# Softmax of a windowed attention: exponentials by head with their sums on ScalarE, in place of one exponential and a sum on VectorE

## What was changed

ScalarE makes the exponentials of a half in eight instructions, one for each head (128 x 64), in place of one of 128 x 512. Each of them also writes the sum of its 64 results to that head's column of `rd`. VectorE's sum and its semaphore go, and the reciprocal waits for ScalarE. ScalarE now also waits until GpSimd has used the `rd` of two halves before. The lists of all five engines are in another order, and two pairs and one triple of letters change their meaning (`gates` and `weighted`, `up` and `gate`, the three kinds of loads). Of the lists only TensorE's string for one layer is shown here.

```diff
 # one layer of the tensor string
-    urvtruss.vrs..truwrvtsuwxv.yts.uwtzvuAvBC.wrxrwyr.wzxByArzCBrsArrtC
+    ru.vtsCru.rvr.struwrvtssuwxtvuyswtvzuvAB..Cwrrxwyr.wzxAyrBzCArsrtB
...
@@ -429,7 +429,7 @@
     s_newton, s_rnorm, s_unit = sem("s_rnorm_op"), sem("s_rnorm"), sem("s_unit")
     s_masks = sem("s_masks")
     s_smax, s_px = sem("s_smax"), sem("s_px")
-    s_sum, s_rd, s_pn, s_pt = sem("s_prob_sums"), sem("s_rd"), sem("s_pn"), sem("s_pt")
+    s_rd, s_pn, s_pt = sem("s_rd"), sem("s_pn"), sem("s_pt")
     s_pxT = [[sem(f"s_pxT_{k}_{s_}") for s_ in range(2)] for k in ("even", "odd")]
     s_v0z, s_v0 = sem("s_v0_zeros"), [sem("s_v0_even"), sem("s_v0_odd")]
     s_statsb, s_mvb, s_var, s_rstdb = (sem(f"s_{n}_b") for n in ("stats", "mv", "var", "rstd"))
@@ -891,8 +891,6 @@
             elif kind == "prob_sums":
                 n, = k
                 dve.wait_ge(s_px, n + 1)
-                engine.tensor_reduce(rd[:, n % 2, :], px[:, n % 2, :, :, :].rearrange("p b k j -> p k b j"), AX_XY, ALU.add).then_inc(s_sum, 1)
-                dve.wait_ge(s_sum, n + 1)
                 engine.reciprocal(rd[:, n % 2, :], rd[:, n % 2, :]).then_inc(s_rd, 1)
             elif kind == "blocks":
                 n, = k
@@ -1096,9 +1094,11 @@
                 n, = k
                 act.wait_ge(s_pt, n - 1)
                 act.wait_ge(*bank_p.empty("scores", n))
-                engine.activation(px[:, n % 2, :, :, :].rearrange("p b k j -> p k b j"),
-                                  sdiff[:, n % 2, :, :].rearrange("p k (j b) -> p k b j", b=2), ACT.Exp,
-                                  scale=8.0).then_inc(s_px, 1)
+                act.wait_ge(s_pn, n - 1)
+                for h_ in range(HU):
+                    m = engine.activation(px[:, n % 2, :, h_, :], sdiff[:, n % 2, h_, :].rearrange("p (j b) -> p b j", b=2), ACT.Exp,
+                                          scale=8.0, accum_out=rd[:, n % 2, h_:h_ + 1])
+                m.then_inc(s_px, 1)
             elif kind == "values":
                 n, = k
                 if n >= 2:
```

More of the change, by code:

```diff
@@ L123 @@
 KINDS = dict(
-    idle="a", mod="b", hT="c", ct="d", rope="e", v="f", pack="g", maxima="h", peaks="i", exps="j", gates="k",
-    weighted="l", divide="m", oT="n", proj="o", norm2="p", rT="q", heads="r", values="s", queries="t", keys="u",
-    scores="v", apply="w", product="x", token_major="y", feature_major="z", up="A", gate="B", down="C",
+    idle="a", mod="b", hT="c", ct="d", rope="e", v="f", pack="g", maxima="h", peaks="i", exps="j", weighted="k",
+    gates="l", divide="m", oT="n", proj="o", norm2="p", rT="q", heads="r", values="s", queries="t", keys="u",
+    scores="v", apply="w", product="x", token_major="y", feature_major="z", gate="A", up="B", down="C",
     write_out="D", norm="E", silu="F", normed="G", qk="H", parts="I", normed2="J", square_sums="K",
     prob_sums="L", blocks="M", statistics="N", scaled="O", outputs="P", tokens="Q", norms="R", fill="S",
-    tables="T", rotate="U", clear="V", norm_parts="W", unit="X", load_after="Y", load="Z", load_constants="0",
+    tables="T", rotate="U", clear="V", norm_parts="W", unit="X", load_constants="Y", load="Z", load_after="0",
     move="1",)
@@ L149 @@
     tensor=(
[L150 to L154, removed]
@@ L155 @@
-        ".uwtzvuAvBC.wxwy.wzxByAzCBACDDD"),
-    vector=(
[L157 to L161, removed]
+        "aaab.cadeefeaeeeaa.g..ggaghaha.giajh.gh.gahg..iahjahjahjikhjihjkjh.ihjkjh.ijhkhlmhjnk..ohijh..phjikjh..i"
@@ new lines @@
+        "hjihkjqjhkihjmjnkjoj.pkjijkj..qk..mno.prrr.qrrsrtru.vtsru.rvr.struwrvtssuwxtvuyswtvzuvAB..Cwrrxwyr.wzxAy"
+        "rBzCArsrtBru.vtsCru.rvr.struwrvtssuwxtvuyswtvzuvAB..Cwrrxwyr.wzxAyrBzCArsrtBru.vtsCru.rvr.struwrvtssuwxt"
+        "vuyswtvzuvAB..Cwrrxwyr.wzxAyrBzCArsrtBru.vtsCru.rvr.struwrvtssuwxtvuyswtvzuvAB..Cwrrxwyr.wzxAyrBzCArsrtB"
+        "ru.vtsCru.rvr.struwrvtssuwxtvuyswtvzuvAB..Cwrrxwyr.wzxAyrBzCArsrtBru.vtsCru.rvr.struwrvtssuwxtvuyswtvzuv"
+        "AB..Cwxwy.wzxAyBzCABDCDD"),
@@ new lines @@
+    vector=(
+        "EFGbeeefHeIeeHIhhhhihhhhhhhhihhihhhhhhihhihhhhihhhhmlhhohihhhhpihhhihhiJhhhimhhhopiJmoprKrJrKKKrKrrKvrKL"
+        "KrMvrKLrMKKKvrLMrxvNOLvMLvMBCLMrxNKOrrxKNKOBKCrKrBrKvrCKLKrMvrKLrMKKKvrLMrxvNOLvMLvMBCLMrxNKOrrxKNKOBKCr"
+        "KrBrKvrCKLKrMvrKLrMKKKvrLMrxvNOLvMLvMBCLMrxNKOrrxKNKOBKCrKrBrKvrCKLKrMvrKLrMKKKvrLMrxvNOLvMLvMBCLMrxNKOr"
+        "rxKNKOBKCrKrBrKvrCKLKrMvrKLrMKKKvrLMrxvNOLvMLvMBCLMrxNKOrrxKNKOBKCrKrBrKvrCKLKrMvrKLrMKKKvrLMrxvNOLvMLvM"
+        "BCLMxNDOxNOBCBDCD"),
@@ L162 @@
     scalar=(
[L163 to L166, removed]
+        "bcdIIgggggjjgggjjjjjjjjjjjjjjjjjPjjnjjjQjjjjjjjjqjjPjjjjnjjQjjjjjjjjqPnQrrrqrRrtrsurtvruRrrsvtruwrstRvsu"
@@ L167 @@
+        "wstuvwtszuvAvwrwrrwzArzRrAtrsurtvruRrrsvtruwrstRvsuwstuvwtszuvAvwrwrrwzArzRrAtrsurtvruRrrsvtruwrstRvsuws"
+        "tuvwtszuvAvwrwrrwzArzRrAtrsurtvruRrrsvtruwrstRvsuwstuvwtszuvAvwrwrrwzArzRrAtrsurtvruRrrsvtruwrstRvsuwstu"
+        "vwtszuvAvwrwrrwzArzRrAtrsurtvruRrrsvtruwrstRvsuwstuvwtszuvAvwwwzAzADDD"),
     gpsimd=(
-        "EpSTpTpUUsUVWsXXXUUXUULWXXULXUXUWLXXUNXUXLLLTNUUsNUWsXXXUUXUULWXXULXUXUWLXXUNXUXLLLTNUUsNUWsXXXUUXUULWXX"
-        "ULXUXUWLXXUNXUXLLLTNUUsNUWsXXXUUXUULWXXULXUXUWLXXUNXUXLLLTNUUsNUWsXXXUUXUULWXXULXUXUWLXXUNXUXLLLNUUsNUWs"
@@ L170 @@
-        "XXXUUXUULWXXULXUXUWLXXUNXUXLLLNN"),
+        "EpSpTpTUUUVssWXXUXUXUULWXXULXUUXWLXXUUXNXLLLTUNUNUssWXXUXUXUULWXXULXUUXWLXXUUXNXLLLTUNUNUssWXXUXUXUULWXX"
+        "ULXUUXWLXXUUXNXLLLTUNUNUssWXXUXUXUULWXXULXUUXWLXXUUXNXLLLTUNUNUssWXXUXUXUULWXXULXUUXWLXXUUXNXLLLUNUNUssW"
+        "XXUXUXUULWXXULXUUXWLXXUUXNXLLLNN"),
     sync=(
-        "YYYZ0ZZZZYYsZ1s1Zss1sZ11s1sZY1s1ss1sZ1Z1s1YYsZY1s1ss1sZ1Z1s1YYsZY1s1sYs1sZ1Z1s1YYsY1s1ss1s1Z1s1YYs1s1ss1"
+        "YZ00Z0Z0ZZ0s1s1s1s0sZ1Z1s1ZZs1s1s1s0sZ1Z1s100Zs1s1s1s0sZ1Z1s100Zs1s1s1s0sZ1Z1s1000Zs1s1s1ss11s100s1s1s1s"
```

## The program it belongs to

```python
def local_attention(q, k, v):            # window w = 32, keys of this window and the one before: 64 per query
    ...
    sim = jnp.einsum('bhwie,bhwje->bhwij', bq, bk2) * QK_SCALE      # QK_SCALE = 8
    sim = jnp.where(mask, -jnp.finfo(sim.dtype).max, sim)
    attn = jax.nn.softmax(sim, -1)
    out = jnp.einsum('bhwij,bhwje->bhwie', attn, bv2)

for i in range(DEPTH):                   # DEPTH = 6
    x = attn_layer(shift_tokens(x), Wqkv[i], q_scale[i], k_scale[i], Wo[i]) + x
    x = ffn_layer(shift_tokens(x), ln_g[i], ln_b[i], W1[i], b1[i], W2[i], b2[i]) + x
```

## The kernel as it stood

| | us |
|---|---|
| median of 3 runs | 465.59 (454.83 to 466.23) |
| profiled execution, its own time | 454.83 |
| its span, slowest core | 453.0 (cores 445.2 to 453.0) |
| TensorE busy | 410.2 (91%) |
| VectorE busy | 340.7 (75%) |
| ScalarE busy | 256.8 (57%) |
| GpSimd busy | 253.5 (56%) |

### Profiler output for the unedited kernel

How to read it: one execution, slowest core, us unless ns; L and a number is a source line. 1 busy time by engine, 2 the same in 40 slices (tenths; PEclk the granted TensorE clock), 3 DMA queues, 4 the chain that set the end, 5 groups by cost and what they waited for, 6 DMA issues and landing times.

```text
span 453.0 us, 15897 instructions; the slowest of 8 cores (445.2 to 453.0 us)
## 1 busy us (share of the span) xinstructions
PE 410.2 (91%) x6724; PEld 282.2 (62%) x6724; DVE 340.7 (75%) x720; ACT 256.8 (57%) x473; POOL 253.5 (56%) x326
## 2 busy tenths in 40 slices
PE   8989899978988999979999899997999989999884
PEld 4535667643566756757567675676756767567673
DVE  1444777657987799876998779987699877998734
ACT  1122557534658485673856748567385674856812
POOL 2000002228984588945789458894578954889500
PEclk9956999999999999999999999999999999999989
DMA  7990000001253204355043550455403334023220
GB/s 184 220 268 6 2 1 2 3 0 27 81 142 102 66 1 123 91 148 149 0 123 90 145 153 0 121 132 142 130 2 104 92 93 128 1 59 96 63 60 17
DMA packets 30658, 38.15 MB, mean 84 GB/s; under 512 B 4094, under 2 KB 22268, under 8 KB 30588
## 3 DMA queue, kind: packets, MB, share of 16 engines
q1 hardware_dynamic: 30012, 36.12, 29.8%
q10 hardware_dynamic: 576, 1.02, 1.2%
HBM read 18.84 MB, written 0.20 MB: 42 GB/s over the span
## 4 chain that ended last, share of the span: by engine, by line
PE 39%; DVE 23%; POOL 13%; SPq 7%; DMA 7%; issue 7%; ACT 3%; DVEq 0%; POOLq 0%; ACTq 0%
SPq L1286 6%; DMA pxT<-pt 6%; DVE turned L873 5%; PE psum L613 4%; PE psum L472 4%; POOL rotated L1217 4%; POOL rotated L1196 4%; PE psum L687 4%; PE psum L494 3%; PE psum L676 3%; DVE ssq L881 3%; DVE hid L937 2%; PE psum L660 2%; POOL px L1222 2%; PE psum L578 2%
## 5 line engine op out<-in xcount | busy, mean ns | idle before, releaser
L873 DVE TENSOR_TENSOR turned<-psum,tabs_l 128x512 f32<-128x512 f32 x144 | 91.2, 678 | 5.7 <-ACT sq L1067 5.1
L1196 POOL TENSOR_TENSOR rotated<-turned 128x512 f32<-128x512 f32 x72 | 91.1, 1271 | 2.4 <-DVE turned L873 2.4
L613 PE MATMUL psum<-wqkv,r_in 128*128 128x512 f32 x144 | 76.5, 620 | 2.0 <-DVE turned L873 1.4
L1217 POOL TENSOR_TENSOR rotated<-rotated,rnorm 128x512 f32<-128x512 f32 x72 | 74.1, 1041 | 1.0
L1222 POOL TENSOR_TENSOR px<-px,rd 128x512 f32<-128x512 f32 x36 | 37.8, 1049 | 40.8 <-DVE rd L896 40.8
L1067 ACT ACTIVATE sq<-psum 128x512 f32<-128x512 f32 x72 | 43.0, 598 | 24.6 <-PE psum L613 23.7
L676 PEld LDWEIGHTS psum<-pxT,v 64*64 64x64 f32 x2304 | 38.4, 134 | 19.5 <-issue 12.6
L676 PE MATMUL psum<-pxT,v 64*64 64x32 f32 x2304 | 43.7, 221 | 6.8 <-DMA pxT<-pt 6.5
L881 DVE TENSOR_REDUCE ssq<-sq 128x8 f32<-128x512 f32 x72 | 46.6, 674 | 1.0 <-ACT sq L1067 0.8
L1159 POOL TENSOR_TENSOR rstd_a<-var_a,halves_a 128x1 f32<-128x1 f32 x3 | 1.7, 551 | 80.0 <-DVE var_a L854 80.0
L971 ACT ACT_TABLE_LOAD x34 | 43.6, 1283 | 2.2 <-PEq L1408 1.7
(11 more groups left out here) (142 smaller groups left out, 742.3 us busy)
## 6 DMA issues: line engine op xcount, KB each, us to landing
wqkv<-in_wqkv SPq DMA_DIRECT2D x18, 512.0 KB, 4.8
pxT<-pt SPq DMA_DIRECT2D x144, 64.0 KB, 2.1
v<-v SPq DMA_DIRECT2D x36, 192.0 KB, 2.8
wo<-in_wo SPq DMA_DIRECT2D x6, 512.0 KB, 5.0
w<-in_w SPq DMA_DIRECT2D x6, 341.0 KB, 4.7
v<-v SPq DMA_DIRECT2D x24, 64.0 KB, 2.0
w<-in_w SPq DMA_DIRECT2D x6, 128.0 KB
rope<-in_rope SPq DMA_DIRECT2D x1, 512.0 KB, 8.1
```

What stands on the lines that cost most here:

```text
L613: engine.matmul(bank(h % 2), shifted(r_in, t), wqkv[:, i % 2, which, half * HU * DH:(half + 1) * HU * DH], start=True, stop=True).then_inc ...
L873: m = engine.tensor_tensor(turned_at(h % NROT, c), x_[:, :, :, c, :].broadcast_to([P, HU, 2, DH // 2]), tab[:, :, :, c, :].broadcast_to([P ...
L1196: engine.tensor_tensor(rotated[:, n % 4, which, :, :], parts[:, 0, :, :], parts[:, 1, :, :], ALU.add).then_inc(s_rot, 1)
L1217: engine.tensor_tensor(rotated[:, h // 2 % 4, which, :, :], rotated[:, h // 2 % 4, which, :, :], r_, ALU.mult).then_inc(s_unit, 1)
```

## A guess before measuring

No engine was taken as full; load on the fuller engines and softmax step length were to count. 465.6 + 12 (longer step) - 5 (VectorE's removed sums) = 472.6, about 473 us, range 455 to 492.

## On the chip

The kernel became slower: 477.49 us, median of 12 runs (468.87 to 503.83), against 465.59 us, median of 13 (451.04 to 485.42). The medians differ by 11.9 us, or 2.6%.

A forecast was written before the change was run, and what follows sets the result against it.

The forecast's parts named there:

- ScalarE becomes the cost, and the kernel slower: Six windowed-attention layers: added ScalarE work outweighs VectorE's saving; about 473 us, chance 0.56 of over 2% slower.
- Eight exponentials take 2.7 us per half with their sums, from a range of 2.1 to 3.9: ScalarE's softmax: eight 64-column Exps at 0.26 us, 2.1 us, plus sum readouts of nothing to 0.229 us each; 2.7 taken.
- ScalarE comes to 50 of 58 us, fuller than VectorE was: One layer's 58 us stretch: ScalarE gains 6 x 2.0 = 12 us on 37.83, delaying squares and copies out of PSUM.
- The softmax step grows by 1.3 us: Each half in the layers: Exp plus sum, 0.69 + 0.68 us, becomes 2.7 us, 1.3 us longer.
- A quarter of that growth lies on the path, 12 us in all: Softmax step in the layers: a quarter of 1.3 us counts, 0.33 us over 36 halves, adding 12 us.
- VectorE's relief gives back 5 us: VectorE's sums in the layers: of 36 x 0.68 = 24.5 us removed, 5 us returns where VectorE set the pace.
- The new order hides a part: Rebuilt step order: hides part of the 1.3 us longer softmax step, so only a quarter was counted on the path.
- The first attention stays as it is: First attention, outside the six layers: expected unchanged, with no time added or saved.

## Afterwards

### Why the prediction was right about the direction and too small in size

**The main cause of the slower time is that the eight small exponentials with their sums keep ScalarE 1.27 us longer per half (1.95 us against 0.68), and the copies and squares behind them reach TensorE and VectorE later.** A run shows it in which nothing else was changed: with the old softmax in the new order, and five spare exponentials with sums (1.22 us) behind each half's own, that nobody waits for, the six layers took 370.0 us, against 361.3 us without them and 373.6 us in the changed kernel. Of the 12.3 us that the new code costs in this order, net of what VectorE's relief gives back, the bare load reproduces 8.7. An estimated 2 to 4 of these come through TensorE's clock, which was at its lower level for 14.6 us of the layers instead of 7.2, as much as in the changed kernel (between cores of one execution, each us of it went with 0.3 to 0.55 us more in the layers). The remaining 3.6 us were not taken apart. A longer softmax step does not explain them: from the end of the subtraction to the reciprocal it takes 2.56 us in the changed kernel and 2.53 with the old code in the same order. With two of the five spare exponentials moved ahead of the half's own, that step became 0.13 us longer and the layers took 1.4 us more.

Point by point:

- *ScalarE becomes the cost, and the kernel slower.* The direction is right: ratio 1.0395 (1.0313 to 1.0476). Forecast was 7 us on 465.6, or 1.5%; measured were 12 us between the medians (477.5 and 465.6), and 4% by the ratio.
- *Eight exponentials take 2.7 us per half with their sums, from a range of 2.1 to 3.9.* Too high: 1.95 us, below the range. The single lengths were nearly right (0.26 us forecast, 0.248 measured; reading a sum 0.188), but neighbours overlap, and a pair starts every 0.245 us. An estimate that adds lengths of rows overstates a burst of small instructions. The Trainium skill, page "ScalarE: Activation LUTs", section "What ACT_TABLE_LOAD costs", gives an ACTIVATE with immediate scale and bias 186 ns + 0.833 ns per element and an overlap of about 93 ns between neighbours. By it an Exp of 64 columns is an estimated 239 ns, and the trace agrees (248); exponentials without sums would start every 146 ns, by the same estimate, where the run with the split alone had 165.
- *ScalarE comes to 50 of 58 us, fuller than VectorE was.* Wrong, from the same term: it came to 127.15 of 171 us, 74%, below the 85% that VectorE had before. The load cost 8.7 us all the same. Its place in the chain of waits went from none of the leading lines to 11.8% for the exponentials.
- *The softmax step grows by 1.3 us.* Wrong: from the end of the subtraction to the reciprocal it went from 2.01 to 2.56 us (mean of all halves), and the new order with the old code is at 2.53 already. There VectorE's sum stands behind other work of VectorE, and the eight exponentials take the place of that wait. The forecast also left out the hand-over to VectorE's sum (a third of a microsecond) and had the exponentials too long.
- *A quarter of that growth lies on the path, 12 us in all.* This is the step that failed in the mechanism. The length that the code adds in the new order is 0.03 us and not 1.3, and what costs is the load, which the prediction named beside it and gave no term of its own. That the 12 us lie near the 12.3 us of the new code is luck, the more so as the 12.3 us are net of VectorE's relief, where the forecast came to 7.
- *VectorE's relief gives back 5 us.* Too much, as far as the old order shows: with its sum left out altogether, and nothing added to ScalarE, it gained 2.5 us of layers (358.7 to 356.2), and that includes a shorter softmax step (2.01 to 1.32 us). In the new order this was not tried. The 85% busy engine was not what set the pace.
- *The new order hides a part.* Right, and larger than thought: the new code in the old order took 392.3 us in the layers and 1.0701 of the time before (1.0564 to 1.0838). The new order takes the code's cost down from 33.6 to 12.3 us. An estimated 9 to 16 of the 33.6 us come through TensorE's lower clock (36.6 us of the layers instead of 7.5, at 0.3 to 0.55 us each); in the new order it lasted 14.6 us.
- *The first attention stays as it is.* Wrong, and with the relief the step that made the size too small: its instructions are the same, but their order isn't. On a core with the same mean clock (0.983) in both the layers began at 91.6 us instead of 87.6. The old softmax in the new order shows the same (89.6 to 93.7 us), and with 2.6 us more in the layers that kernel was at 1.0153 of the time before (1.0093 to 1.0213). By the median of all cores in all executions the order costs 6.0 us (446.9 to 452.9) and the code 12.9 (to 465.8). So about a third of the loss comes from the order and two thirds from the exponentials.

The sum, then: 12.3 us for the new code in the layers, 2.6 for the order in the layers, and 2 to 4 for the order in the first attention, 17 to 19 us in all, against the 16.7 us by which the median core's span grew (449.5 to 466.2).

### What to carry to other kernels

Before work is moved from a full engine to an emptier one, ask what stands behind it in the new queue. Here 1.2 us per half on an engine that was 65% busy cost 8.7 us, while 0.68 us per half taken off one that was 85% busy brought 2.5 (in the other order). Before a longer step is priced, look whether the step waits for its engine's other work anyway: here the longer exponentials replaced a wait of VectorE's sum, and the step stayed as it was. Folding a reduction into an activation saves the reduction but may split the activation; the price is the pace of the small instructions, which is to be read from starts in a burst and not from their lengths. And an order of steps fits the durations it was laid for: the same code cost 34 us in one order and 12 in another, part of it by the clock that TensorE lost in its waits, so a change of code and a change of order have to be timed apart.

### What the runs showed of the hardware that was not expected

- An exponential whose sum is taken shows as two instructions, ACTIVATE of 248 ns and ACTIVATION_READ_ACCUMULATOR of 188 ns; back to back they start every 0.245 us, and without the reading every 0.165 us.
- TensorE was at the lower clock for 7.5 us of the layers in the kernel before, for 23.4 us with the exponentials split in the old order and for 36.6 us with their sums as well; in the new order it was 7.2 us with the old code and 14.6 us with the new. The stretch at the lower level came behind a wait of TensorE (busy 0.36 us of the 2 before one of them).
- TensorE's granted clock also fell in the first attention. In the profiled executions of the old order it did so between 20 and 60 us on 11 of 32 cores, mostly for 14 us or more, and in those of the new order on 24 of 32, mostly for 3 or 7 us. On cores that kept the full clock the layers began at 86.5 to 87.8 us in the old order and at 89.6 or 89.7 us in the new. From 20 to 40 us core 1 of the old softmax in the new order had 0.83 and core 7 of the changed kernel 0.91; TensorE, idle products included, had been busy 18.29 us of the first 20 there. Core 5 of the old softmax in the new order kept 1.00, and began the layers at 89.6 us where core 1 began at 91.9. So about 2 us of the 4 go with this fall, and the other 2 come without it (windows of those two cores):

```profile
20.00:40.00 20.00, 19.65 (x74) 9.97 (x74) 8.69 (x15) 6.09 (x12) 0.00 (x0) 0.83 0.41 137
```

```profile
20.00:40.00 20.00, 19.65 (x90) 10.09 (x88) 11.65 (x21) 7.63 (x14) 0.00 (x0) 1.00 0.37 124
```

Why the clock fell on one core and not on the other, with the same busy time ahead of it, was not tried.
